# A four-layer transformer on one core: places of hand-ordered steps moved, one link cut from the maxima, first batches taken tile by tile

## The chip, the cores and the metric

One core of one Trainium2 chip. The metric is the device time of one launch in microseconds (us); lower is better. Engines: TensorE (PE; PEld is its weight load), VectorE (DVE), ScalarE (ACT), GpSimd (POOL) and SyncE (SP, which only issues transfers here). "SPq" and "ACTq" in a row is the issue of a transfer by SP or by ACT.

## The reference, cut to what matters

x has 8 batches of 512 tokens with 128 numbers each, in float32. Four layers follow each other, each of the form

```
xn = layernorm(x)
x  = x + attention_n(xn) + ffn_n(xn)
```

- Layer 0: causal attention, 16 heads of 8, and routed experts (16 experts, the 4 best for each token).
- Layer 1: linear attention with a decaying state, and routed experts (8 experts, the best one).
- Layer 2: causal attention, 16 heads of 8, and a base projection plus one of 8 adapters, chosen for each batch by the smallest of 8 reconstruction losses:

```
recon  = relu(x @ Wd1[e] + bd1[e]) @ Wd2[e] + bd2[e]     for e in 0..7
losses = mean((recon - x) ** 2)
idx    = argmin(losses)                                  one for each batch
```

- Layer 3: full attention with a relative bias, and the sum of 2 chosen experts (matmul, gelu, matmul) for each batch.

The softmax subtracts the maximum of each row of scores before the exponential.

## The kernel before, in words

x stays in SBUF. The attention layers 0, 2 and 3 run batch by batch; a batch has 4 groups of 4 heads, and a group is cut into score blocks of up to 512 columns (10 in layers 0 and 2, 16 in layer 3). A score block takes one "slot" of time. Scores are computed twice. `pe_max` (L548, mask L554) computes them once, query rows down, in a ring of three banks, and `dve_max` (L565, L571) takes the maximum of each row. At a group's last maximum a short chain on VectorE (L581 to L586) writes minus the maximum as three bfloat16 parts; `pe_max_rows` (L597) turns them into rows, `act_max_rows` (L604) copies these out of the bank, and `store_max_rows` (L533) sends them by a transfer on ACT's queue behind the q operand. Then `pe_scores` (L618, masks L624, L629) computes the scores again, keys down, with the maxima subtracted by the same matmul, so its first block of a group waits for that transfer. `act_exp` (L639), `pe_attend` (L654), `act_attended` (L662), a transposition "turn" (L668), `dve_divide` (L674, L675). Behind a batch's last group come turn_att (L683), copy_att (L688), out and add_out.

Ahead of each batch stand center, scale, norm (the layernorm), then k, q, v (L437, L434). k is split into parts on VectorE (split_k, L446 and L447; split_k_rest, L452 and L453), q on ScalarE (split_q, L463 and L465) and GpSimd (L471 to L476), v by add_v (L481). SP stores the parts (L499, L502) and spreads them over partitions in four pieces, one for each group of heads, two transfers of 288 KB each (`sp_spread`, L525 and L527). `behind_row` holds a piece back until so many rows of maxima of the batch before have landed (4 rows a batch, so 5 is the first row of the piece's own batch).

Layer 2 has beside this hidden (two matmuls, L2175), relu (L2147, ScalarE), rebuild (four steps of two matmuls each, L2182, banks r0 to r7), differ (recon minus x, L2223, VectorE), square (L2151, ScalarE, summing up a loss), loss (L2188, TensorE, waits for all 8 squares) and choose. The buffer of differences has two places, so differ 2i waits for square 2i-2. Layer 3 has hidden (L2471), gelu (L2424, ScalarE), mix and add_mix, out and add_out (L2558).

The order of work is written by hand. `lay_out` (L780) gives each step a place, in slots of its batch's first score, and sorts all steps by place; each engine takes its own steps in that one order (`take_steps`, L756), so a step that waits holds all behind it on its engine. The steps k, q, v, hidden, rebuild, loss, max_rows, turn and the like share two PSUM banks (`Turns`, L110): a bank is used in the order of the steps, and `take` (L329) waits until the step that had it before is emptied.

```
L794  ahead = LAST_MAX + (len(L.maxes) - 1 - i) * S / len(L.maxes)
L801  turn = begin - LAST_MAX + (L.rows_late if g == 1 else 0.0)
      steps += [(turn + 3.2, "max_rows", g, 0, b), ...
                (end + 5.6, "turn", g, 0, b), (end + 6.4, "divide", g, 0, b)]
```

At the start of layers 1 and 2 the first batch waits for the expert layer before it: GpSimd fetches each tile's rows of expert outputs, VectorE adds them to x (L1003 in layer 1, two tiles at a time; L987 in layer 2), then takes statistics (L1854, L376) and aggregates (L1858, L380) of all four tiles.

Of the kernel before, what the change touches and what calls it, by code (L numbers as in the profile page):

```python
# [8 lines left out]
ALU = mybir.AluOpType  # L9
# [8 lines left out]
NT = T // P  # L18
# [19 lines left out]
E3, TOP3 = 8, 2  # L38
# [112 lines left out]
def build(nc, a, out, layers=(0, 1, 2, 3)):  # L151

    stack = ExitStack()
    with stack:
# [96 lines left out]
        def attention_plan(n, causal, early, late, mx_banks, st_banks, p_ring, scale, biased=False, copies=1):  # L251
# [11 lines left out]
            L.rows_late = 0.8 if biased else 0.0  # L263
            L.behind_row = {0: 2, 1: 3, 2: 4} if biased else {2: 3, 3: 4}
# [109 lines left out]
        def dve_norm(dve, L, b):  # L374
            for t in range(NT):
# [182 lines left out]
        def dve_max(dve, L, b, g, i):  # L558
# [24 lines left out]
            link(dve, L, dve.scalar_tensor_tensor(out=L.mr[:], in0=m, scalar=-1.0, in1=nm[:, :, 0, :],  # L583
                                                  op0=ALU.mult, op1=ALU.subtract))
            link(dve, L, dve.tensor_copy(nm[:, :, 1, :], L.mr[:]))
# [194 lines left out]
        def lay_out(L, own):  # L780
# [6 lines left out]
            for n in range(NBATCH):  # L787
                b = whole(n)
                for g in range(NG):
# [11 lines left out]
                    turn = begin - LAST_MAX + (L.rows_late if g == 1 else 0.0)  # L801
# [204 lines left out]

        def dve_rows_added(dve, L, b):

            dve.wait_ge(L.got_free.sem, L.got_free.at(b, NT))
            settle(dve)  # L1010
# [86 lines left out]
        def layer0():  # L1097
# [39 lines left out]
            def own(n):  # L1137
# [5 lines left out]
                    (-40.0, "k", 0), (-39.2, "split_k", 0), (-37.6, "split_k_rest", 0),  # L1143
                    (-38.0, "q", 0), (-37.3, "split_q", 0), (-36.0, "v", 0), (-35.2, "add_v", 0)]
                choose = [
                    (-34.0, "logit", 0), (-33.2, "gate0", 0), (-32.2, "gate_exp", 0), (-31.5, "gate1", 0),
                    (-29.6, "gate2", 0), (-25.6, "rank", 0), (-24.7, "slots", 0), (-23.0, "gates", 0)]
                if n == 0:
                    choose[4:] = [(-14.0, "gate2", 0), (-10.0, "rank", 0), (-8.2, "slots", 0), (-6.4, "gates", 0)]
                if n == 1:  # L1150
# [5 lines left out]
                    (48.2, "turn_att", 0), (48.9, "copy_att", 0), (50.2, "out", 0), (51.0, "add_out", 0)]  # L1156
# [251 lines left out]
        def layer1():  # L1408
# [411 lines left out]
            def dve_prog(dve):  # L1820
# [27 lines left out]
                def center(b, _):  # L1848
                    if L.before:
                        dve_rows_added(dve, L.before, b)  # L1850
# [128 lines left out]
                def add_rows(b, p):  # L1979
                    dve_add_pair(dve, L.before, b, p)  # L1980
# [34 lines left out]
        def layer2():  # L2015
# [32 lines left out]
            def own(n):  # L2048
# [3 lines left out]
                if L.before and n:  # L2052
                    back += [(-62.0 if n > 1 else -60.0, "locate", 0)]
                return start + back + [
                    (-48.0, "center", 0), (-44.0, "scale", 0), (-42.0, "norm", 0), (-41.3, "copy_norm", 0),
                    (-40.0, "k", 0), (-39.2, "split_k", 0), (-37.6, "split_k_rest", 0),
                    (-38.0, "q", 0), (-37.3, "split_q", 0), (-36.0, "v", 0), (-35.2, "add_v", 0),
                    (-34.0, "hidden", 0), (-33.3, "relu", 0), (-32.4, "hidden", 1), (-31.7, "relu", 1)] + [
                    step for i in range(E2 // 2) for at in [-17.0 + 4.0 * (i - 1) if n == 0 and i else (-27.7, -21.9, -18.3, -11.8)[i]]
                    for step in ((at, "rebuild", i), (at + 0.7, "differ", 2 * i), (at + 1.6, "square", 2 * i),  # L2060
                                 (at + 0.8, "differ", 2 * i + 1), (at + 2.3, "square", 2 * i + 1))] + [
                    (-4.5 if n == 0 else -7.8, "loss", 0), (-3.7 if n == 0 else -7.0, "choose", 0),
                    (39.0, "a", 0), (39.7, "copy_a", 0),
                    (48.2, "turn_att", 0), (48.9, "copy_att", 0), (50.4, "out", 0), (51.4, "add_out", 0)]
# [149 lines left out]
            def dve_prog(dve):  # L2214
# [49 lines left out]
        def layer3():  # L2264
# [41 lines left out]
            def own(n):  # L2306
# [128 lines left out]
            def pe_steps(pe):  # L2435
# [291 lines left out]
```

## Time and profile before

| what | before |
|---|---|
| median of 3 runs | 2467.57 us (2463.65 to 2467.97) |
| the profiled execution | 2473.23 us |
| its span, first to last instruction | 2471.4 us |
| mean granted TensorE clock of it | 0.961 |
| TensorE busy | 2204.7 us, 89% |
| VectorE busy | 1552.6 us, 63% |
| ScalarE busy | 1251.9 us, 51% |
| GpSimd busy | 485.1 us, 20% |

The stages follow each other: layer 0's attention to 455 us, its experts to 757, layer 1's start to 790, its attention to 1192, its experts to 1322, layer 2 to about 1880 with a start of some 80 us, layer 3 to the end.

A row of a timeline gives the start, the busy time, the engine and line, the operation with what it writes and reads, and the count; in brackets stands how long that engine had been idle, and what ended the wait. A granted clock of 1.00 is 2.4 GHz, 0.50 is 1.2 GHz.

### The profile page before, as it was taken

Reading aid. Unit: us, or ns where it says so; the run is one execution under the profiler, and the core shown is the slowest. Engines: PE = TensorE matmul, PEld = TensorE weight load, DVE = VectorE, ACT = ScalarE, POOL = GpSimd, SP = SyncE. Lnnn points to the kernel's source line nnn. Section 1 sums busy time; section 2 is a strip of 40 time slices with the busy share of each in tenths; the row PEclk is TensorE's granted clock in tenths of the full one; section 3 lists DMA queues with packets and bytes.
Section 4 is the critical chain, followed back from the end, with each engine's and each line's share of the span. In section 5 each row is a group of like instructions: output and inputs, shape, how many; then the busy total and the mean of one; then the engine's idle time right before and its main releaser. Section 6 shows DMA issues by size and latency. Waiting matters only on the chain. (4 is left out here: it accounts for less than half of the span.)

```text
span 2471.4 us, 45948 instructions
## 1 busy us (share of the span) xinstructions
PE 2204.7 (89%) x15686; PEld 1368.9 (55%) x15686; DVE 1552.6 (63%) x4383; ACT 1251.9 (51%) x2385; POOL 485.1 (20%) x527
## 2 busy tenths in 40 slices
PE   5899999999994799999996899989987999999998
PEld 3555555799993467667894344444453433444343
DVE  5788888111112588887432777777776777788773
ACT  3555555555543333332233455555553666666665
POOL 3444443000004444440002111111101000111100
PEclk8999999999996799999997699999998999999999
DMA  4222222587773101110563222111131111111110
GB/s 132 93 93 88 81 85 89 162 229 223 227 227 110 32 25 30 29 30 5 165 193 87 72 65 61 59 59 59 55 90 58 35 64 62 46 63 54 50 46 15
DMA packets 142985, 213.06 MB, mean 86 GB/s; under 512 B 23416, under 2 KB 96017, under 8 KB 142753
## 3 DMA queue, kind: packets, MB, share of 16 engines
q1 hardware_dynamic: 130544, 187.68, 24.9%
q0 software_dynamic: 10240, 20.99, 2.9%
q8 instruction: 127, 2.08, 0.4%
q10 hardware_dynamic: 1968, 1.44, 0.2%
q14 instruction: 106, 0.86, 0.1%
HBM read 157.98 MB, written 50.89 MB: 85 GB/s over the span
## 5 line engine op out<-in xcount | busy, mean ns | idle before, releaser
L639 ACT ACTIVATE arena<-bank 128x512 f32<-128x512 f32 x1152 | 669.3, 599 | 488.9 <-PE bank L629 296.0
L565 DVE TENSOR_REDUCE arena<-bank 128x1 f32<-128x512 f32 (+4 forms) x1216 | 718.6, 615 | 284.9 <-PE bank L554 172.7
L548 PE MATMUL bank<-arena 125*128 125x512 bf16 (+3 forms) x1536 | 463.7, 340 | 27.1 <-DVE arena L565 15.8
L618 PE MATMUL bank<-arena 128*128 128x512 bf16 (+3 forms) x1536 | 444.5, 330 | 22.2 <-DMA arena<-arena 12.0
L654 PE MATMUL bank<-arena 128*32 128x512 f32 (+3 forms) x3072 | 317.4, 496 | 0.8 <-ACT arena L639 0.7
L618 PEld LDWEIGHTS bank<-arena 128*128 128x128 bf16 x1536 | 139.1, 99 | 274.7 <-ACT arena L639 169.0
L971 POOL DMA_INDIRECT back_rows<-sorted_out,back_now x160 | 157.9, 987 | 509.1 <-issue 221.7
L548 PEld LDWEIGHTS bank<-arena 125*128 125x128 bf16 x1536 | 144.0, 100 | 182.0 <-DVE arena L565 99.3
L1254 ACT ACTIVATE arena<-bank,arena 128x256 f32<-128x256 f32 x316 | 130.2, 470 | 145.1 <-PE bank L1304 145.1
L1399 DVE TENSOR_TENSOR arena<-bank,arena 128x256 f32<-128x256 f32 x79 | 33.6, 425 | 268.2 <-PE bank L1075 268.2
L1075 PE MATMUL bank<-arena 128*128 128x128 f32 x1632 | 198.7, 276 | 0.3 <-ACT arena L1254 0.3
L1075 PEld LDWEIGHTS bank<-arena 128*128 128x128 f32 x1632 | 190.3, 192 | 0.6 <-issue 0.5
L554 PE MATMUL bank<-mask_q,identb 128*128 128x128 bf16 (+2 forms) x704 | 178.1, 253 | 0.0
L1199 POOL DMA_INDIRECT sorted_in<-xn,arena x128 | 124.0, 968 | 196.2 <-PE bank L629 151.5
L629 PE MATMUL bank<-mask_k,identb 128*128 128x256 bf16 (+1 forms) x640 | 161.7, 253 | 0.0
L1304 PE MATMUL bank<-arena 128*128 128x256 f32 x632 | 151.5, 384 | 2.5 <-DMA arena<-in_L_ffn_w 2.0
L654 PEld LDWEIGHTS bank<-arena 128*32 128x32 f32 x3072 | 70.8, 108 | 106.1 <-issue 60.3
L1304 PEld LDWEIGHTS bank<-arena 128*128 128x128 f32 x632 | 115.0, 192 | 17.3 <-DMA arena<-in_L_ffn_w 4.5
L408 POOL TENSOR_SCALAR rstd<-mean_var 128x4 f32<-128x4 f32 x32 | 7.4, 230 | 495.5 <-DVE mean_var L380 446.7
L1654 ACT ACTIVATE arena<-bank 128x512 f32<-128x512 f32 x64 | 38.2, 597 | 129.0 <-PE bank L1717 129.0
L571 DVE CUSTOM_DVE_ANT_0 arena<-bank,arena 128x256 f32<-128x256 f32 (+1 forms) x256 | 89.0, 348 | 0.0
L1814 PE MATMUL bank<-arena 128*128 128x256 f32 x368 | 84.9, 385 | 2.3 <-DMA arena<-in_L_ffn_w 2.3
(269 smaller groups left out, 3385.4 us busy)
## 6 DMA issues: line engine op xcount, KB each, us to landing
arena<-k_parts SPq DMA_DIRECT2D x96, 288.0 KB
arena<-q_parts SPq DMA_DIRECT2D x96, 288.0 KB
arena<-in_L_ffn_w SPq DMA_DIRECT2D x79, 320.0 KB, 3.6
arena<-in_L_ffn_w SPq DMA_DIRECT2D x79, 258.0 KB, 2.8
arena<-sorted_in SPq DMA_DIRECT2D x102, 128.0 KB, 2.8
sorted_out<-arena SPq DMA_DIRECT2D x102, 128.0 KB, 3.5
arena<-in_L_ffn_w SPq DMA_DIRECT2D x23, 512.0 KB, 3.9
k_parts<-arena SPq DMA_DIRECT2D x24, 384.0 KB
```

Of the source, the lines that this page charges most:

```text
L548: ins = pe.matmul(mx[:, k * w:(k + 1) * w], Qx[0:KMAX, h, q * P:(q + 1) * P], Kx[0:KMAX, h, 0:w], start=(k == 0 or not L.causal), stop=not ...
L554: ins = pe.matmul(edge, identb[:], mask_q[:].unsqueeze(1).to_broadcast([P, n_heads, P]), start=False, stop=True, skip_group_check=True)
L565: ins = dve.reduce_max(L.mx[:, g % 2, q, heads[0]:heads[-1] + 1], mx[:, 0:w * len(heads) - far].rearrange("p (j k) -> p j k", k=w - far), ...
L618: ins = pe.matmul(st[:, c:c + w], Kx[:, h, kb * P:(kb + 1) * P], Qx[:, h, T - w:T], start=(c == 0), stop=not (L.causal or far), skip_group ...
L629: ins = pe.matmul(edge, identb[:], mask_k[:].unsqueeze(1).to_broadcast([P, len(at), P]), start=False, stop=True, skip_group_check=True)
L639: act.activation(L.probs[:, n % L.PR, 0:w], st[:, 0:w], ACT.Exp, scale=L.scale).then_inc(L.st_free.sem, 1)
L654: ins = pe.matmul(bank[2][j * VW:(j + 1) * VW, T - w:T], copy_of(L.Vx, b)[:, kb, g * HG + j, :], L.probs[:, (n + i) % L.PR, c:c + w], star ...
L971: pool.indirect_dma_start(back_rows[:, t, k, :], None, L.ys, bass.IndirectOffsetOnAxis(L.back_now[b.parity][:, r:r + 1], 0)).then_inc(L.go ...
L1075: ins = pe.matmul(bank[2 + j % 2][:, h * D:(h + 1) * D], L.hT[j % 2][:, f, h * P:(h + 1) * P], down(j, f), start=(f == 0), stop=(f == 3))
L1199: pool.indirect_dma_start(L.xs, bass.IndirectOffsetOnAxis(L.slot_now[b.parity][:, r:r + 1], 0), xn[b.parity][:, r // TOP0, :], None).then_ ...
L1254: act.activation(L.hT[j % 2][:, c, :], bank[4 + n % 4][:, c % 2 * BLK:(c % 2 + 1) * BLK], ACT.Gelu, bias=L.wbuf[j % 3][:, L.B1 + c:L.B1 + ...
L1304: ins = pe.matmul(bank[4 + n % 4][:, c % 2 * BLK:(c % 2 + 1) * BLK], L.wbuf[j % 3][:, L.W1 + c * P:L.W1 + (c + 1) * P], L.xT[j % 2][:], st ...
```

## The change

Five edits in one:

1. **The chain of maxima.** The second part of the maxima is computed straight from the maxima by one instruction on VectorE; the copy from `mr` (L585) is gone, and the instruction that writes `mr` is no longer waited for ahead of it.
2. **Pieces held.** In layer 0 piece 1 is now held until 3 rows of the batch before have landed, piece 2 until 4, piece 3 until the first row of its own batch; before, piece 2 waited for 3 and piece 3 for 4, and piece 1 for none. Layers 2 and 3 keep theirs.
3. **First batch tile by tile** in layers 1 and 2: each tile's rows are added, then its statistics and its aggregate taken, before the next tile. The steps center and norm return at once in that batch.
4. **Places in layers 0 and 2**: k a little earlier, q, v, logit and the gates, turn_att and out later; in layer 2 also center, scale, hidden, relu, the rebuilds with differ and square, loss and choose.
5. **Layer 3**: the delay of group 1's rows goes, hidden 1 and gelu 1 come ahead of hidden 0 and gelu 0, turn_att comes 0.8 slot later and out 2.4 slots later; mix names all hidden parts that it needs.

```
-            L.rows_late = 0.8 if biased else 0.0
-            L.behind_row = {0: 2, 1: 3, 2: 4} if biased else {2: 3, 3: 4}
+            L.behind_row = {0: {1: 3, 2: 4, 3: 5}, 2: {2: 3, 3: 4}, 3: {0: 2, 1: 3, 2: 4}}[n]
...
-            link(dve, L, dve.scalar_tensor_tensor(out=L.mr[:], in0=m, scalar=-1.0, in1=nm[:, :, 0, :],
+            mark(L, dve.scalar_tensor_tensor(out=L.mr[:], in0=m, scalar=-1.0, in1=nm[:, :, 0, :],
+                                             op0=ALU.mult, op1=ALU.subtract))
+            link(dve, L, dve.scalar_tensor_tensor(out=nm[:, :, 1, :], in0=m, scalar=-1.0, in1=nm[:, :, 0, :],
                                                   op0=ALU.mult, op1=ALU.subtract))
-            link(dve, L, dve.tensor_copy(nm[:, :, 1, :], L.mr[:]))
             dve.tensor_tensor(nm[:, :, 2, :], L.mr[:], nm[:, :, 1, :],
                               ALU.subtract).then_inc(L.nm_ready.sem, 1)
...
-                    turn = begin - LAST_MAX + (L.rows_late if g == 1 else 0.0)
+                    turn = begin - LAST_MAX
...
+        def dve_add_tiles_first(dve, L, after, b, p):
+            for t in (2 * p, 2 * p + 1):
+                dve.wait_ge(L.got[t].sem, L.got[t].at(b, 16 * L.K))
+                settle(dve)
+                row = x[:, b.index * NT + t, :]
+                for k in range(L.K):
+                    if k > 0:
+                        dve.wait_ge(L.add_chain.sem, L.add_chain.at(b, 3 + t * (L.K - 1) + k))
+                    r = (b.index * NT + t) * L.K + k
+                    ins = dve.scalar_tensor_tensor(out=row, in0=back_rows[:, t, k, :], scalar=L.gates[:, bass.ds(r, 1)],
+                                                   in1=row, op0=ALU.mult, op1=ALU.add)
+                    ins.then_inc(L.got_free.sem if k == L.K - 1 else L.add_chain.sem, 1)
+                dve.wait_ge(L.got_free.sem, L.got_free.at(b, t + 1))
+                settle(dve)
+                dve.bn_stats(stats[:, t, :], row).then_inc(after.stat.sem, 1)
+                dve.wait_ge(after.stat.sem, after.stat.at(b, 2 * t + 1))
+                settle(dve)
+                dve.bn_aggr(mean_var[:, t, :], stats[:, t, :]).then_inc(after.stat.sem, 1)
...
 (layer 0)
-                    (-40.0, "k", 0), (-39.2, "split_k", 0), (-37.6, "split_k_rest", 0),
-                    (-38.0, "q", 0), (-37.3, "split_q", 0), (-36.0, "v", 0), (-35.2, "add_v", 0)]
+                    (-40.2, "k", 0), (-39.4, "split_k", 0), (-37.4, "split_k_rest", 0),
+                    (-37.6, "q", 0), (-36.9, "split_q", 0), (-35.6, "v", 0), (-34.8, "add_v", 0)]
-                    (-34.0, "logit", 0), (-33.2, "gate0", 0), (-32.2, "gate_exp", 0), (-31.5, "gate1", 0),
-                    (-29.6, "gate2", 0), (-25.6, "rank", 0), (-24.7, "slots", 0), (-23.0, "gates", 0)]
+                    (-33.2, "logit", 0), (-32.4, "gate0", 0), (-31.6, "gate_exp", 0), (-30.9, "gate1", 0),
+                    (-29.4, "gate2", 0), (-25.6, "rank", 0), (-24.7, "slots", 0), (-23.0, "gates", 0)]
-                    (48.2, "turn_att", 0), (48.9, "copy_att", 0), (50.2, "out", 0), (51.0, "add_out", 0)]
+                    (49.0, "turn_att", 0), (49.7, "copy_att", 0), (51.0, "out", 0), (51.8, "add_out", 0)]
...
 (layer 2; k to add_v as in layer 0)
-                    (-48.0, "center", 0), (-44.0, "scale", 0), (-42.0, "norm", 0), (-41.3, "copy_norm", 0),
+                    (-46.5, "center", 0), (-43.4, "scale", 0), (-41.8, "norm", 0), (-41.1, "copy_norm", 0),
-                    (-34.0, "hidden", 0), (-33.3, "relu", 0), (-32.4, "hidden", 1), (-31.7, "relu", 1)] + [
-                    step for i in range(E2 // 2) for at in [-17.0 + 4.0 * (i - 1) if n == 0 and i else (-27.7, -21.9, -18.3, -11.8)[i]]
+                    (-33.4, "hidden", 0), (-32.7, "relu", 0), (-31.8, "hidden", 1), (-31.1, "relu", 1)] + [
+                    step for i in range(E2 // 2) for at in [-17.0 + 4.0 * (i - 1) if n == 0 and i else (-22.4, -20.0, -12.2, -9.8)[i]]
                     for step in ((at, "rebuild", i), (at + 0.7, "differ", 2 * i), (at + 1.6, "square", 2 * i),
                                  (at + 0.8, "differ", 2 * i + 1), (at + 2.3, "square", 2 * i + 1))] + [
-                    (-4.5 if n == 0 else -7.8, "loss", 0), (-3.7 if n == 0 else -7.0, "choose", 0),
+                    (-4.5 if n == 0 else -6.3, "loss", 0), (-3.7 if n == 0 else -5.5, "choose", 0),
-                    (48.2, "turn_att", 0), (48.9, "copy_att", 0), (50.4, "out", 0), (51.4, "add_out", 0)]
+                    (49.0, "turn_att", 0), (49.7, "copy_att", 0), (51.0, "out", 0), (51.8, "add_out", 0)]
...
 (layer 3)
-                    (40.2, "hidden", 0), (40.3, "hidden", 1), (GELU_STEP + 0.2, "gelu", 0), (GELU_STEP + 0.3, "gelu", 1),
+                    (40.2, "hidden", 1), (40.4, "hidden", 0), (GELU_STEP + 0.2, "gelu", 1), (GELU_STEP + 0.3, "gelu", 0),
-                    (72.2, "turn_att", 0), (72.9, "copy_att", 0), (74.0, "out", 0), (74.8, "add_out", 0)]
+                    (73.0, "turn_att", 0), (73.7, "copy_att", 0), (76.4, "out", 0), (77.2, "add_out", 0)]
...
-                    ready(pe, L, b, f"h{TOP3 - 1}")
+                    for k in range(TOP3):
+                        ready(pe, L, b, f"h{k}")
```

## Rows read from the trace of the kernel before

**Rows 1.** TensorE's waits over the whole span: waited for: us in total, times, longest

```profile
PE bank L683 <- DVE arena L675: 14.7, 18, 1.1
PE bank L618 <- DMA arena<-arena: 12.0, 12, 2.8
PE bank L2471 <- DVE arena L675: 7.8, 8, 1.0
PE bank L597 <- DVE arena L2223: 7.5, 7, 1.1
PE bank L597 <- DVE arena L586: 7.4, 16, 1.1
PE bank L597 <- DVE x L2558: 5.5, 7, 0.9
PE bank L597 <- ACT arena L2424: 3.5, 8, 0.8
```

**Rows 2.** Windows: us, busy (count) of PE, PEld, DVE, ACT, POOL, then PEclk, DMA, GB/s

```profile
110.00:455.00 345.00, 320.80 (x2878) 187.84 (x2879) 273.07 (x719) 201.02 (x365) 135.53 (x139) 0.99 0.26 88
1400.00:1800.00 400.00, 361.06 (x2919) 193.15 (x2920) 297.02 (x692) 238.17 (x477) 60.00 (x60) 1.00 0.20 62
```

**Rows 3.** Timeline of layer 0's first batch: start, us, line [idle before <-releaser]

```profile
78.04 0.76 ACTq L533 DMA_DIRECT2D arena<-arena  x1
84.38 0.39 PE L618 MATMUL bank<-arena 128*128 128x512 bf16 x1 [2.82 <-DMA arena<-arena]
```

**Rows 4.** Windows: the stretch behind the wait of rows 3

```profile
85.82:89.22 3.40, 3.40 (x21) 1.54 (x14) 1.99 (x8) 1.77 (x4) 0.98 (x2) 0.50 0.43 143
```

**Rows 5.** Timeline of layer 0, a later row of maxima sent alone

```profile
291.46 0.73 ACTq L533 DMA_DIRECT2D arena<-arena  x1
294.04 0.78 SPq L525 DMA_DIRECT2D arena<-k_parts  x1
```

**Rows 6.** Timeline of VectorE: end of one group's maxima

```profile
1620.80 0.17 DVE L585 CAST arena<-arena 128x16 bf16<-128x16 f32 x1
1621.01 0.17 DVE L586 TENSOR_TENSOR arena<-arena 128x16 bf16<-128x16 f32 x1
```

**Rows 7.** Timeline of layer 2: q, its split and first hidden matmul

```profile
1572.22 1.13 PE L437 MATMUL bank<-xnT,arena 128*128 128x512 f32 x2 [0.73 <-DVE arena L447]
1573.38 0.69 ACT L463 ACTIVATE arena<-bank,arena 128x512 f32<-128x512 f32 x1 [1.26 <-PE bank L437]
1579.39 1.13 PE L2175 MATMUL bank<-xnT,arena 128*128 128x512 f32 x2 [0.47 <-DVE arena L481]
```

**Rows 8.** Page, costliest groups: exponentials and maxima, count, busy us, mean ns, idle before

```profile
L639 ACT ACTIVATE arena<-bank 128x512 f32<-128x512 f32 x1152 | 669.3, 599 | 488.9 <-PE bank L629 296.0
L565 DVE TENSOR_REDUCE arena<-bank 128x1 f32<-128x512 f32 (+4 forms) x1216 | 718.6, 615 | 284.9 <-PE bank L554 172.7
```

**Rows 9.** Timeline at the start of layer 1, VectorE

```profile
782.21 2.19 DVE L1003 SCALAR_TENSOR_TENSOR x<-back_rows,gates,x 128x128 f32<-128x128 f32 x8 [6.82 <-DMA back_rows<-sorted_out,back_now]
785.67 0.38 DVE L1858 BATCH_NORM_AGGREGATE mean_var<-stats 128x2 f32<-128x6 f32 x4
```

**Rows 10.** Timeline of layer 2, TensorE: the first rebuilds of a batch

```profile
1595.99 0.66 PE L668 MATMUL bank<-ident,arena 128*128 128x128 f32 x4 [0.20 <-ACT arena L604]
1598.11 1.13 PE L2182 MATMUL bank<-arena 32*128 32x512 f32 x4 [0.35 <-DVE arena L675]
```

**Rows 11.** Chain that ended last, layer 2: the same rebuild, next batch

```profile
1658.55 1.13 PE bank L2182 x4
```

**Rows 12.** Timelines of VectorE and TensorE: end of a layer 2 batch

```profile
1613.99 1.40 DVE L2223 SCALAR_TENSOR_TENSOR arena<-bank,arena,xnT 128x512 f32<-128x512 f32 x2
1616.50 1.13 DVE L987 SCALAR_TENSOR_TENSOR x<-back_rows,gates,x 128x128 f32<-128x128 f32 x4
1617.06 0.34 PE L2188 MATMUL bank<-arena,ones 128*128 128x8 f32 x2
1620.40 0.39 PE L548 MATMUL bank<-arena 125*128 125x256 bf16 x2 [1.01 <-DVE arena L565]
```

More of the change, by code:

```diff
@@ L374, in dve_norm @@
         def dve_norm(dve, L, b):
+            if b.index == 0 and L.n == 2 and L.before:
+                return
             for t in range(NT):
@@ L1848, in center @@
                 def center(b, _):
+                    if L.before and b.index == 0:
+                        return
                     if L.before:
@@ L1979, in add_rows @@
                 def add_rows(b, p):
-                    dve_add_pair(dve, L.before, b, p)
+                    if b.index == 0:
+                        dve_add_tiles_first(dve, L.before, L, b, p)
+                    else:
+                        dve_add_pair(dve, L.before, b, p)
                 each_trip(dve, {"decay": decay, "locate": locate, "table": table, "add_rows": add_rows, "center": center, "scale": scale, "phi": phi, "logit": logit, "rank": rank, "turn_k": turn_k,
@@ L2054, in own @@
                 return start + back + [
-                    (-48.0, "center", 0), (-44.0, "scale", 0), (-42.0, "norm", 0), (-41.3, "copy_norm", 0),
-                    (-40.0, "k", 0), (-39.2, "split_k", 0), (-37.6, "split_k_rest", 0),
-                    (-38.0, "q", 0), (-37.3, "split_q", 0), (-36.0, "v", 0), (-35.2, "add_v", 0),
-                    (-34.0, "hidden", 0), (-33.3, "relu", 0), (-32.4, "hidden", 1), (-31.7, "relu", 1)] + [
-                    step for i in range(E2 // 2) for at in [-17.0 + 4.0 * (i - 1) if n == 0 and i else (-27.7, -21.9, -18.3, -11.8)[i]]
+                    (-46.5, "center", 0), (-43.4, "scale", 0), (-41.8, "norm", 0), (-41.1, "copy_norm", 0),
+                    (-40.2, "k", 0), (-39.4, "split_k", 0), (-37.4, "split_k_rest", 0),
+                    (-37.6, "q", 0), (-36.9, "split_q", 0), (-35.6, "v", 0), (-34.8, "add_v", 0),
+                    (-33.4, "hidden", 0), (-32.7, "relu", 0), (-31.8, "hidden", 1), (-31.1, "relu", 1)] + [
+                    step for i in range(E2 // 2) for at in [-17.0 + 4.0 * (i - 1) if n == 0 and i else (-22.4, -20.0, -12.2, -9.8)[i]]
                     for step in ((at, "rebuild", i), (at + 0.7, "differ", 2 * i), (at + 1.6, "square", 2 * i),
                                  (at + 0.8, "differ", 2 * i + 1), (at + 2.3, "square", 2 * i + 1))] + [
-                    (-4.5 if n == 0 else -7.8, "loss", 0), (-3.7 if n == 0 else -7.0, "choose", 0),
+                    (-4.5 if n == 0 else -6.3, "loss", 0), (-3.7 if n == 0 else -5.5, "choose", 0),
                     (39.0, "a", 0), (39.7, "copy_a", 0),
-                    (48.2, "turn_att", 0), (48.9, "copy_att", 0), (50.4, "out", 0), (51.4, "add_out", 0)]
+                    (49.0, "turn_att", 0), (49.7, "copy_att", 0), (51.0, "out", 0), (51.8, "add_out", 0)]
             lay_out(L, own)
@@ L2248, in add_rows @@
                 def add_rows(dve, L, b, _):
+                    if b.index == 0:
+                        for p in range(NT // 2):
+                            dve_add_tiles_first(dve, L.before, L, b, p)
+                        return
                     dve_add_rows(dve, L.before, b, 0)
```

## The prediction, made before any run of the changed kernel

> **What bounds the kernel now.** I read the page first (TensorE busy 89% of the span, the next engine 63%), then TensorE's waits, then the windows of the steady stretches, then the timeline at each wait. TensorE is the bound in all three softmax layers, and what can be won or lost is its idle time. In layer 2 it is busy 361.06 of 400 us, at full clock [rows 2]; a batch there takes 1658.55 − 1598.11 = 60.44 us [rows 10, 11], so 400 us hold 6.6 batches and each has (400 − 361.06)/6.6 = 5.9 us of idle time. Layer 0 leaves 24.2 idle of 345 us [rows 2]. The idle time is many short waits for one small step on VectorE, ScalarE or a transfer [rows 1], so moving places can close some and open others. A measurement of this kernel can tell about 0.2% (5 us) from no change.
>
> The sum is made against the profiled execution, 2473.23 us (span 2471.4, 1.8 around it); that is 5.7 above the median of the runs, 2467.57. I add the sum to the median.
>
> **Layer 0, pieces held: −7.1.** In its first batch the row of group 2 is sent at 78.04 and the score block that needs it starts at 84.38, after 2.82 us of waiting: 6.3 us for 12 KB, beside pieces 0 and 1 that SP issued just before [rows 3]. Sent with the queue quiet, a row released the next piece 294.04 − 291.46 = 2.6 us later [rows 5]. Behind the wait the clock is 0.50 (1.2 GHz) for 3.40 us of unbroken matmuls [rows 4], half of which is lost. Holding piece 1 until row 3 takes both pieces from in front of that row: −(2.82 + 1.7) = −4.5. Of the other eleven waits for a row, 9.2 us [rows 1], six stand in layer 0's later batches, together 2.6: I take them as gone. The rest is in layers whose pieces stay. What the hold delays: piece 1 is used by the maxima of group 1 of the next batch; released by row 3 (group 2) it lands some 7 us later and is wanted about 11 us after its release, so nothing waits for it. Behind it on SP's queue are pieces 2 and 3 and the next batch's stores, all wanted later still. Bounds: 0, if the row is slow for another reason, and −12 − 1.7, if all the waits go.
>
> The Trainium skill speaks against this edit ("DMA: Bandwidth & Descriptors", section "Queues, rings and completion order"): each DMA engine takes turns between the queue rows that it has work for, packet by packet, so a row on ACT's queue would pass SP's pieces after a packet or so, and holding them would win nothing. By that the sum would be 7.1 higher; the 6.3 us against 2.6 speak for the pieces being in the way.
>
> **Layer 0, places: −2.1.** With k 0.2 slot earlier and q 0.4 later, q's wait for split_k (0.73 in layer 2 [rows 7], the same here) falls to about 0.45. logit later: −0.5 (the same kind of wait for add_v as hidden's 0.47 [rows 7]). turn_att 0.8 slot later: its wait for divide, 14.7/18 = 0.82 [rows 1], loses about 0.4. Against that, split_q now stands behind an exponential (0.60 [rows 8]) on ScalarE and v behind split_q: v waits about 0.8. Net −0.35 in each of six batches. The gates move with logit and feed the sort, which has slack.
>
> **Chain of maxima: −1.7.** From the CAST to the next link it is 1621.01 − 1620.80 = 0.21 us [rows 6]. The chain runs 96 times, but TensorE waited for its end only 16 times (7.4 us [rows 1]); I take eight, group 0 of each batch in layer 0, as in layer 2 other steps end last. Bounds: 0 and −3.4.
>
> **First batches: −2.0.** At layer 1's start the last rows are there at 782.21, and the aggregates end at 786.05 [rows 9]. Tile by tile, only the two late tiles' adds remain: four dependent adds of 0.27 and their hops, about 1.5, then statistics and aggregate of one tile, 0.8: 784.5. −1.5, all on the path, as the layer waits there. In layer 2 the same chain loses most of it to hops: −0.5. Bounds: 0 and −4.
>
> **Layer 2, places: +23, and +2 for the clock.** For each of seven batches (the first has places of its own).
>
> What goes: the row of group 3 waited 7.5/7 = 1.07 for differ [rows 1], which moves away; the wait of the maxima ring, 1.01 [rows 12], which came from add_rows among the maxima; the row of group 0, 7.4/16 = 0.46 [rows 1]; of q's wait 0.28. Together 2.8.
>
> What comes:
> - norm, center having 1.3 slots less ahead of it: +0.5 (between 0 and 1.13, one add_rows [rows 12]).
> - v behind one exponential: +0.6 [rows 8].
> - hidden 0 no longer waits for add_v (0.47 [rows 7]), but relu 0 now stands behind an exponential, and hidden 1 waits 0.97: +0.5.
> - The first rebuild takes the bank that turn filled and divide empties. From turn to rebuild the bank needs 1598.11 − 1595.99 = 2.12 us [rows 10]; between the two in the new order stand only 1.05 us of matmuls: 1.07 against 0.35, +0.7. The second and third by the same count +0.3 and +0.5. They stand in pairs 2.4 slots apart, and four squares (0.69 each, as split_q's pass over as many numbers [rows 7]) crowd in among the exponentials, so scores of group 2 wait: +0.7.
> - The loss is the costliest. rebuild 3 now stands 3.5 slots ahead of it. Behind the rebuild's end come add_rows 1.13 and a maximum 0.62 on VectorE, both differs 1.40, then two exponentials 1.20 and the last square 0.69 on ScalarE: 5.0 us [rows 7, 8, 12]. TensorE has about 2.8 us of scores, maxima and attends in between, as I count the steps: it waits 2.3. (By the mean slot, 361.06/265 = 1.36 us, it would have 3.7, and wait 1.4.) Before, squares were long done when the loss came: it ran without waiting [rows 12].
>
> Together 6.1; net +3.3 a batch, +23. My bounds are +2 and +4 a batch, +14 and +28; nothing at all of the loss's wait is the first rival. After a wait of 2.82 the clock fell once [rows 3, 4], while no wait of layer 2 now brings it down (1.00 [rows 2]). 2.3 is between: I take +2, bounds 0 and 7 x 1.7 = 12.
>
> **Layer 3: −8.6**, seven batches. turn_att 0.8 slot later: −0.2 of 0.82. The row of group 1, 0.8 slot earlier, passes ahead of out, for whose emptying it waited 5.5/7 = 0.79 [rows 1]: −0.65. hidden waited 7.8/8 = 0.98 for divide [rows 1]; hidden 1 takes the other bank, so that goes: −0.98. But with gelu 0 last, the row of group 3, which waited 3.5/8 = 0.44 for gelu [rows 1], waits one gelu more, about 0.6 (ScalarE over 512 columns [rows 7, 8]). −1.23 a batch. Mix's further wait is for a step done some 20 slots earlier: nothing. Row 1's earlier send on ACT's queue passes no other transfer.
>
> **The sum:** −7.1 − 2.1 − 1.7 − 2.0 + 25 − 8.6 = +3.5: 2467.57 + 3.5 = 2471.
>
> **The rivals.**
> - A, faster, 2453: the wait at the loss doesn't come (add_rows and the maximum end before rebuild 3 does, so differ starts at once and the squares fit in). 7 x 2.3 + 2 = 18 less; 2445 if the rebuilds' waits come to half only as well (7 x 1.1 = 8). For it: VectorE is busy only 297 of 400 us [rows 2]. Against: five steps must each be on time, and add_rows stands right there. Chance 0.32.
> - B, slower, 2481: the mechanism is the clock at the loss in layer 2. If a wait of 2.3 us does what 2.82 did, 1.7 is lost in each of seven batches, 12 instead of 2. It decides as soon as that wait passes some value between the 1.1 that leaves the clock up now and 2.82. Chance 0.17.
> - C, slower, 2478: the pieces were not what delayed the rows; 7.1 is not won. For it the rule above, against it the rows that came in 2.6. Chance 0.10.
> - D, the change does nothing measurable because the waits only trade places inside each batch: 2468. Chance 0.05.
>
> **How the numbers follow.** My forecast has 0.36: no change, but with 0.04 of it in the slower part, for the upper bounds of the layer 2 terms. Faster is A: 0.32. Slower is B, C and that 0.04: 0.31. Same is the rest of the forecast and D: 0.37. The range reaches to A with its lower end and past B by the 5 that the bound of +28 adds to +23: 2445 to 2486. The forecast's own is 2464 to 2477.
>
> **What would show it.** In the changed profile: no wait of 2.8 us and no half clock at 84 us; rows in layer 0 that land in about 2.6 us; no CAST in the chain; aggregates of layer 1 at about 1.5 us after the last add; in layer 2 a wait of some 2.3 us at L2188 once a batch, put down to the square, and some 1.1 at the first rebuild put down to divide; the period of a batch 63.7; in layer 3 no wait at hidden, and 1.0 at the row of group 3. It is wrong if layer 2's period is below 61.5 (then A), if the clock there is below 0.98 (B), or if layer 0's rows still take over 4 us beside a held piece (C).

## The result and the profile after

The changed kernel takes 2477.52 us, median of 20 runs (2466.94 to 2481.35); the kernel before, run beside it as often, 2469.11 (2463.61 to 2474.11). The ratio is 1.0029, interval 1.0019 to 1.0038: slower by 0.3%, about 7 us. The profiled execution took 2474.94 us with a span of 2473.2, against 2473.23 and 2471.4 before, so the traces explain +1.8 of it: that of before lies 4 above its median, that of after 3 below.

A span that hardly moved hides large movements. From the starts of the same work in both timelines:

| stretch | before, us | after, us | change of its length |
|---|---|---|---|
| start to layer 1's first normalised rows on TensorE | 788.91 | 772.12 | -16.8 |
| to layer 2's first loss | 1380.50 | 1361.07 | -2.6 |
| to layer 2's last loss | 1798.13 | 1789.39 | +10.7 |
| to layer 3's first gelu | 1937.76 | 1929.01 | 0.0 |
| to layer 3's last gelu | 2438.22 | 2438.29 | +8.8 |
| to the end | 2471.4 | 2473.2 | +1.7 |

The first stretch, layer 0 with its experts and layer 1's start, won 17 us, and layers 2 and 3 gave it all back. (Line numbers have moved. TensorE: L618 is now L620, L597 is L599, L434 is L435, L683 is L685, L548 is L549, loss L2188 is L2216, rebuild L2182 is L2210. VectorE: L565 is L566, differ L2223 is L2251, add_rows L987 is L989, divide L675 is L677, the chain's end L586 is L588. ScalarE: split_q L465 is L466, square L2151 is L2179, gelu L2424 is L2456. Queues: L533 is L534, L525 is L526, L499 is L500.) The first view is TensorE's waits after (waited for: us in total, times, longest), beside [rows 1]:

```profile
PE bank L620 <- DMA arena<-arena: 19.8, 10, 4.4
PE bank L435 <- ACT arena L466: 15.1, 17, 1.4
PE bank L2216 <- ACT arena L2179: 14.4, 7, 2.3
PE bank L2210 <- DVE arena L677: 11.1, 14, 0.9
PE bank L685 <- DVE arena L677: 9.1, 12, 0.9
PE bank L599 <- ACT arena L2456: 8.1, 8, 1.4
PE bank L599 <- DVE arena L588: 4.5, 11, 1.0
```

The reader is to see three new things. The wait for a row's transfer has grown, 19.8 where it was 12.0; the loss waits for the square seven times, up to 2.3; and v waits for split_q, 17 times. What went: hidden's wait for divide, and the row's wait for differ and for add_out, are no longer there. The windows of the steady stretches (columns as in [rows 2], the last of them layer 3), and layer 3 in the kernel before:

```profile
110.00:455.00 345.00, 327.84 (x2950) 197.87 (x2951) 263.29 (x716) 208.63 (x384) 133.07 (x139) 1.00 0.29 95
1400.00:1800.00 400.00, 353.75 (x2820) 187.96 (x2821) 281.33 (x685) 231.18 (x462) 55.68 (x60) 0.98 0.18 58
1880.00:2400.00 520.00, 484.16 (x3036) 204.03 (x3035) 399.34 (x1270) 326.04 (x564) 51.33 (x63) 0.98 0.16 52
```
```profile
1880.00:2400.00 520.00, 486.30 (x3064) 203.74 (x3064) 411.09 (x1302) 327.33 (x566) 51.32 (x63) 0.99 0.16 53
```

Layer 0's matmuls fill 327.84 of 345 us where they filled 320.80 [rows 2]; the end of that window already lies in the experts now, as the last turn_att starts at 436.32 us where it started at 450.29. Layer 2's clock is 0.98 where it was 1.00 [rows 2]; layer 3's is 0.98 where it was 0.99.

**Layer 3: piece 0 meets a row.** The timeline of the changed kernel, SP's and ACT's queues and the matmul that waits:

```profile
1977.93 0.38 SPq L500 DMA_DIRECT2D k_parts<-arena  x1
1984.24 0.81 SPq L526 DMA_DIRECT2D arena<-k_parts  x1
1985.83 0.73 ACTq L534 DMA_DIRECT2D arena<-arena  x1
1992.01 0.39 PE L620 MATMUL bank<-arena 128*128 128x512 bf16 x1 [2.62 <-DMA arena<-arena]
```

SP stores the parts of the next batch at 1977.93 and issues piece 0 at 1984.24; the row of group 2 goes out 1.6 us later, and its score block starts 6.2 us after that, having waited 2.62. In the kernel before, the same two stand further apart:

```profile
1984.40 0.38 SPq L499 DMA_DIRECT2D k_parts<-arena  x1
1990.05 0.80 SPq L525 DMA_DIRECT2D arena<-k_parts  x1
1995.11 0.73 ACTq L533 DMA_DIRECT2D arena<-arena  x1
```

Piece 0 was 5.1 us ahead of the row and is now 1.6 us ahead. It starts relatively later, because SP's steps "pick" (the experts of the next batch) and the store of the finished batch wait for out, and the stores of k and q stand behind them on the same queue: out moved 2.4 slots. Six batches in a row have this wait, of 1.8 to 2.6 us, 13.5 us together.

**Layer 2: the loss.** Timelines of VectorE, ScalarE and TensorE at the end of a batch:

```profile
1476.42 1.13 DVE L989 SCALAR_TENSOR_TENSOR x<-back_rows,gates,x 128x128 f32<-128x128 f32 x4
1477.77 1.41 DVE L2251 SCALAR_TENSOR_TENSOR arena<-bank,arena,xnT 128x512 f32<-128x512 f32 x2 [0.22 <-DVE x L989]
1478.56 0.63 ACT L2179 ACTIVATE arena<-arena 128x512 f32<-128x512 f32 x1 [1.88 <-DVE arena L2251]
1479.66 0.62 ACT L2179 ACTIVATE arena<-arena 128x512 f32<-128x512 f32 x1
1480.52 0.57 PE L2216 MATMUL bank<-arena,ones 128*128 128x8 f32 x2 [2.26 <-ACT arena L2179]
```

The windows behind it and behind the next batch's loss, two us each (columns as in [rows 2]):

```profile
1480.00:1482.00 2.00, 1.48 (x8) 1.16 (x9) 1.90 (x9) 1.56 (x5) 0.00 (x0) 0.60 0.00 0
1484.00:1486.00 2.00, 2.00 (x20) 0.97 (x12) 1.54 (x5) 0.96 (x2) 0.58 (x1) 1.00 0.00 0
1543.00:1545.00 2.00, 2.00 (x22) 1.39 (x26) 1.82 (x9) 1.89 (x5) 0.00 (x0) 1.00 0.00 0
```

add_rows, then both differs, then the squares with an exponential between, and the loss 2.26 us late. Behind this one the clock fell (0.60 in the two us from 1480, 1.00 again from 1484); behind the next, after a wait of 2.25, it did not. Of six such waits of 2.25 or 2.26 us four were followed by a fall to half clock.

### The profile page after: what moved, and what is told of

Read it like the earlier page. It is cut to its first block and busy times, and to the rows that moved or that the text cites. A ratio compares the mean times of both kernels' runs of the same rounds, so it can differ in the third digit from the quotient of the medians.

```text
span 2473.2 us, 45965 instructions
## 1 busy us (share of the span) xinstructions
PE 2205.5 (89%) x15686; PEld 1367.2 (55%) x15686; DVE 1532.9 (62%) x4383; ACT 1252.8 (51%) x2385; POOL 479.7 (19%) x527
## 5 line engine op out<-in xcount | busy, mean ns | idle before, releaser
L566 DVE TENSOR_REDUCE arena<-bank 128x1 f32<-128x512 f32 (+4 forms) x1216 | 719.6, 614 | 308.1 <-PE bank L555 186.7
L549 PE MATMUL bank<-arena 125*128 125x512 bf16 (+3 forms) x1536 | 464.2, 340 | 18.6 <-DVE arena L566 7.7
L620 PE MATMUL bank<-arena 128*128 128x512 bf16 (+3 forms) x1536 | 446.3, 332 | 32.4 <-DMA arena<-arena 19.8
L656 PE MATMUL bank<-arena 128*32 128x512 f32 (+3 forms) x3072 | 324.5, 505 | 0.8 <-ACT arena L641 0.7
L620 PEld LDWEIGHTS bank<-arena 128*128 128x128 bf16 x1536 | 138.9, 99 | 284.2 <-ACT arena L641 175.7
L549 PEld LDWEIGHTS bank<-arena 125*128 125x128 bf16 x1536 | 144.3, 100 | 178.9 <-DVE arena L566 83.1
```

Source lines behind the costliest of these rows:

```text
L549: ins = pe.matmul(mx[:, k * w:(k + 1) * w], Qx[0:KMAX, h, q * P:(q + 1) * P], Kx[0:KMAX, h, 0:w], start=(k == 0 or not L.causal), stop=not ...
L566: ins = dve.reduce_max(L.mx[:, g % 2, q, heads[0]:heads[-1] + 1], mx[:, 0:w * len(heads) - far].rearrange("p (j k) -> p j k", k=w - far), ...
L620: ins = pe.matmul(st[:, c:c + w], Kx[:, h, kb * P:(kb + 1) * P], Qx[:, h, T - w:T], start=(c == 0), stop=not (L.causal or far), skip_group ...
L656: ins = pe.matmul(bank[2][j * VW:(j + 1) * VW, T - w:T], copy_of(L.Vx, b)[:, kb, g * HG + j, :], L.probs[:, (n + i) % L.PR, c:c + w], star ...
```

## The experiments

Every kernel below was timed in five rounds beside the kernel before. Periods are one batch, from the timelines: layer 0 by the starts of turn_att (the sixth less the first, over 5), layer 2 by those of its loss (the seventh less the second, over 5), layer 3 by those of its gelu (the seventh less the first, over 6).

| kernel | median, us | before beside it | ratio (95%) | period L0 | L2 | L3 |
|---|---|---|---|---|---|---|
| before | 2469.11 | | 1 | 49.90 | 60.44 | 72.08 |
| changed | 2477.52 | 2469.11 | 1.0029 (1.0019 to 1.0038) | 48.30 | 62.17 | 73.75 |
| l3_out_back | 2465.85 | 2468.47 | 0.9991 (0.9980 to 1.0003) | | | 72.14 |
| l3_piece0_held | 2455.56 | 2468.47 | 0.9946 (0.9930 to 0.9962) | | | 70.51 |
| l2_add_rows_later | 2470.54 | 2468.47 | 1.0007 (0.9996 to 1.0019) | | 61.83 | |
| l2_loss_mended | 2472.96 | 2471.89 | 1.0003 (0.9991 to 1.0014) | | 61.85 | |
| l2_places_back | 2460.84 | 2468.47 | 0.9968 (0.9957 to 0.9980) | | 59.77 | |
| l0_pieces_free | 2490.26 | 2467.85 | 1.0094 (1.0077 to 1.0110) | 50.90 | | |
| l0_places_back | 2478.20 | 2467.85 | 1.0051 (1.0036 to 1.0066) | 49.16 | | |
| chain_back | 2474.46 | 2467.85 | 1.0032 (1.0018 to 1.0045) | | | |
| tiles_back | 2476.17 | 2467.85 | 1.0026 (1.0012 to 1.0039) | | | |
| best1 | 2439.70 | 2471.89 | 0.9866 (0.9852 to 0.9880) | | 59.79 | 70.78 |
| best2 | 2435.44 | 2471.89 | 0.9856 (0.9841 to 0.9871) | | 59.80 | 69.96 |
| l2_front_moved | 2441.64 | 2470.38 | 0.9880 (0.9863 to 0.9897) | | 60.41 | |

### Layer 3: which edit makes the row late

l3_out_back:

```
-  (73.0, "turn_att", 0), (73.7, "copy_att", 0), (76.4, "out", 0), (77.2, "add_out", 0)]
+  (73.0, "turn_att", 0), (73.7, "copy_att", 0), (74.0, "out", 0), (74.8, "add_out", 0)]
```

> The changed kernel with layer 3's out and add_out back at 74.0 and 74.8. Theory S (SP's queue): out 2.4 slots later keeps SP's pick, and behind it the stores and piece 0 of the next batch, 2.7 us longer, so piece 0 meets the row of group 2; then here the seven waits of 1.8 to 2.6 us at the first block of group 2 go, and the falls of the clock behind them; the row of group 1 may wait some 0.5 to 0.8 us a batch for add_out again. Time 2464 to 2469, against 2477.5 of the changed kernel. Rival R (rows): the wait comes from group 1's row being sent 0.8 slot earlier or from hidden 1 ahead of hidden 0; then the waits of about 2.4 us stay and the time is 2476 to 2482.

l3_piece0_held:

```
-  L.behind_row = {0: {1: 3, 2: 4, 3: 5}, 2: {2: 3, 3: 4}, 3: {0: 2, 1: 3, 2: 4}}[n]
+  L.behind_row = {0: {1: 3, 2: 4, 3: 5}, 2: {2: 3, 3: 4}, 3: {0: 3, 1: 3, 2: 4}}[n]
```

> The changed kernel with piece 0 of layer 3 held until 3 rows of the batch before have landed (2 before), so that it cannot meet the row of group 2; out stays at 76.4. Theory S: the row of group 2 then lands in about 2.6 us, the seven waits of 1.8 to 2.6 us go with the clock's falls, about -17: 2460 to 2463. Rival R: the row is slow for another reason than piece 0, the waits stay: 2476 to 2480. A third way: piece 0 comes too late for the maxima of the next batch's group 0, which would show as a wait for a transfer at the maxima of 1 us or more a batch: 2470 and more.

Queues of l3_out_back, and its wait for add_out:

```profile
1975.52 0.81 SPq L526 DMA_DIRECT2D arena<-k_parts  x1
1981.19 0.73 ACTq L534 DMA_DIRECT2D arena<-arena  x1
```
```profile
PE bank L599 <- DVE x L2591: 11.1, 7, 1.7
```

Queues of l3_piece0_held:

```profile
1985.85 0.73 ACTq L534 DMA_DIRECT2D arena<-arena  x1
1988.07 0.81 SPq L526 DMA_DIRECT2D arena<-k_parts  x1
```

Both speak for theory S. With out back, piece 0 is 5.7 us ahead of the row again and the waits at group 2 (six, not the seven of the expectations) are gone, at the price of 11.1/7 = 1.6 a batch for add_out (more than the 0.8 expected): the ratio falls by 0.4%, some 9 us. With out left and the piece held, the row lands 2.2 us after its issue (piece 0, released by it, is issued at 1988.07), no wait takes its place, and the gain is 0.8%, 20 us; the period, 70.51, is 1.6 below that of before. The maxima did not miss the later piece. Rival R is out: rows_late and the order of hidden are the changed ones in both.

### Layer 2: places, loss, VectorE

l2_places_back puts back every place of layer 2 (cut at the `...`):

```
-  (-46.5, "center", 0), (-43.4, "scale", 0), (-41.8, "norm", 0), (-41.1, "copy_norm", 0),
+  (-48.0, "center", 0), (-44.0, "scale", 0), (-42.0, "norm", 0), (-41.3, "copy_norm", 0),
...
-  (-22.4, -20.0, -12.2, -9.8)[i]
+  (-27.7, -21.9, -18.3, -11.8)[i]
...
```

> The changed kernel with all of layer 2's places as before (the other edits stay). If the places are what costs layer 2 its 61.9 us a batch, the period comes back to 60.44 or a little less (the chain of maxima is a link shorter), the clock there to 1.00: -10 to -13, 2464 to 2468. If another edit (the chain, the first batch) costs it, the period stays near 61.9 and the time near 2477.

l2_add_rows_later:

```
-  back = [(-49.5, "add_rows", 0)] if L.before else []
+  back = [(-48.8, "add_rows", 0)] if L.before else []
```

> The changed kernel with layer 2's add_rows moved from -49.5 to -48.8, behind differ 6 and 7 instead of ahead of them. Theory D (VectorE's order): the wait at the loss, 2.25 us a batch, falls by add_rows' 1.13 to 1.1, and the clock no longer falls behind it: -8 to -11, 2466 to 2470; norm may wait up to 0.5 more. Rival E: the exponentials ahead of the last square on ScalarE set the end, the wait stays at 2.0 to 2.3 and the time at 2475 to 2479.

l2_loss_mended has that edit and

```
-  (-4.5 if n == 0 else -6.3, "loss", 0), (-3.7 if n == 0 else -5.5, "choose", 0),
+  (-4.5 if n == 0 else -5.5, "loss", 0), (-3.7 if n == 0 else -5.0, "choose", 0),
```

> The changed kernel with layer 2's add_rows behind differ 6 and 7 (-48.8) and the loss at -5.5 (choose -5.0) in place of -6.3. Theory of the prediction: the wait at the loss, 2.25 us a batch, and its clock make up most of what layer 2 loses; it falls below 0.4, -16 to -18, 2459 to 2462, near the 2460.8 of all places as before. Rival: the wait moves to other steps (row of group 0, maxima ring, norm): 2466 and more, with these waits longer by a microsecond a batch.

The places are what costs layer 2 its time: put back, its period is 59.77 and the gain 0.6%, 15 us. That period is 0.67 below the 60.44 of the kernel before, and of the five edits only the chain of maxima still acts in these batches. The waits that read VectorE's results shrank with it; the row of group 3 behind differ, 7.5 in [rows 1], has now

```profile
PE bank L599 <- DVE arena L2251: 5.5, 7, 0.8
```

So beside the old places the shorter chain is worth 0.67 a batch in layer 2, near 5 us in all, where the prediction gave it nothing. Beside the changed places little of it is left: in batches behind which the clock stayed up, chain_back (below) has 62.04 against 61.90.

But my account of which wait costs it fell. With add_rows behind the differs the wait at the loss shrank from 14.4 to 6.3 us in all, as theory D said, and the period only from 62.17 to 61.83; most of that is the clock, which no longer falls, as batches of the changed kernel without a fall took 61.90. With the loss later too, the wait at the loss is gone altogether and the period is the same, 61.85. The waits of l2_loss_mended, then of the changed kernel, where TensorE waits for a bank of the maxima's ring:

```profile
PE bank L549 <- DVE arena L566: 18.0, 32, 1.0
```
```profile
PE bank L549 <- DVE arena L566: 7.7, 11, 1.0
```

18.0 us over 32 waits where it was 7.7 over 11. Each of six batches of layer 2 has two new ones, 0.80 and 0.67 us (nine of 0.16 are in layer 3): two thirds of the 2.25 at the loss moved to the maxima. The rival of that run was right. By these waits VectorE is what is late there, with add_rows, two differs, the chain and the statistics in a few microseconds, and TensorE meets it at the next step that needs VectorE.

l2_front_moved splits the places: on the best version below, layer 2's first half (center to relu, with turn_att and out) as changed, its rebuilds, differs, squares, loss and choose as before.

> As the kernel with both repairs and gelu 0 first (2435.4, layer 2's period 59.8), but with the changed places for layer 2's first half (center to relu, turn_att, out) and those of before only for rebuild, differ, square, loss and choose. Theory V (the moved rebuilds crowd differ 6 and 7 onto VectorE beside add_rows and center at the batch's end): the second half costs nearly all, period 59.8 to 60.3, 2435 to 2439. Rival F: the first half (v behind an exponential, hidden behind relu, norm) costs it, waits of 2.8 against 1.7 a batch: period 60.8 to 61.3, 2442 to 2446.

Period 60.41, between V's 60.3 and F's 60.8, and 2441.6. So against 59.80 with all places back, the first half costs 0.6 of the 2.1 us a batch (61.90 less 59.80, without falls of the clock), and the rebuilds with loss the other 1.5 or so. V holds for the greater part, not for nearly all.

### Layer 0: pieces and places

l0_pieces_free:

```
-  L.behind_row = {0: {1: 3, 2: 4, 3: 5}, 2: {2: 3, 3: 4}, 3: {0: 2, 1: 3, 2: 4}}[n]
+  L.behind_row = {0: {2: 3, 3: 4}, 2: {2: 3, 3: 4}, 3: {0: 2, 1: 3, 2: 4}}[n]
```

> The changed kernel with layer 0's pieces released as before (piece 1 free, piece 2 at row 3, piece 3 at row 4). Theory of the prediction: the rows of layer 0 meet the pieces again; the wait of 2.8 us and the half clock of the first batch come back, and about 0.4 us of waits in each later batch: +7, 2484. Rival C (pieces were not in the way, the places moved the rows): no wait over 1 us comes back, 2476 to 2479.

l0_places_back:

```
-  (-40.2, "k", 0), (-39.4, "split_k", 0), (-37.4, "split_k_rest", 0),
-  (-37.6, "q", 0), (-36.9, "split_q", 0), (-35.6, "v", 0), (-34.8, "add_v", 0)]
+  (-40.0, "k", 0), (-39.2, "split_k", 0), (-37.6, "split_k_rest", 0),
+  (-38.0, "q", 0), (-37.3, "split_q", 0), (-36.0, "v", 0), (-35.2, "add_v", 0)]
...
```

> The changed kernel with layer 0's places as before (pieces stay held). The prediction's term: +2.1, 2479 to 2480. The trace of the changed kernel has layer 0's batch 1.65 us shorter, of which the held pieces explain 0.4 and the chain 0.1; if the places explain the rest, +7, 2484. Waits at logit (0.47) and at turn_att (0.54) come back, v's (0.74) goes.

Waits for a row in l0_pieces_free, and the queues and the waiting matmul of its second batch:

```profile
PE bank L620 <- DMA arena<-arena: 31.4, 17, 4.8
```
```profile
179.96 0.73 ACTq L534 DMA_DIRECT2D arena<-arena  x1
185.13 0.77 SPq L526 DMA_DIRECT2D arena<-k_parts  x1
185.16 0.39 PE L620 MATMUL bank<-arena 128*128 128x512 bf16 x1 [1.69 <-DMA arena<-arena]
```

The changed kernel at the same row:

```profile
176.02 0.73 ACTq L534 DMA_DIRECT2D arena<-arena  x1
178.22 0.77 SPq L526 DMA_DIRECT2D arena<-k_parts  x1
```

Freed, the row takes 5.2 us and TensorE waits 1.69; held, it lands in 2.2, when piece 1 is issued. The hold is worth 0.65%, 16 us, more than twice the 7 that the prediction took from the waits of the kernel before: with the moved places and free pieces, the rows meet the pieces in every later batch for 1.4 to 2.3 us instead of 0.4. By the periods, the hold without the places takes layer 0's batch from 49.90 to 49.16, the places without the hold lengthen it to 50.90, and both together make it 48.30 (the chain is in all three, 0.1 of it). So the places gain only behind the hold. By time l0_places_back is 0.2% above the changed kernel, with intervals that touch. The waits at logit (0.47) and turn_att (0.62) came back and v's (0.74) went, as expected.

The first batch did not do what either expectation said. The wait of 2.8 us [rows 3] did not come back in l0_pieces_free, where that row waits 0.17, and it did not go in l0_places_back:

```profile
71.25 0.79 SPq L526 DMA_DIRECT2D arena<-k_parts  x1
74.10 0.76 ACTq L534 DMA_DIRECT2D arena<-arena  x1
79.78 0.39 PE L620 MATMUL bank<-arena 128*128 128x512 bf16 x1 [2.17 <-DMA arena<-arena]
```

The hold takes piece 1 from in front of this row, but not piece 0, which in layer 0 nothing holds. Whether piece 0 is in the way hangs on the batch's first row, and on a piece that the hold does not reach: piece 3 of the same batch. The changed kernel, piece 3 and the first row:

```profile
50.78 0.77 SPq L526 DMA_DIRECT2D arena<-k_parts  x1
52.72 1.36 ACTq L534 DMA_DIRECT2D arena<-arena  x1
59.95 0.61 PE L620 MATMUL bank<-arena 128*128 128x512 bf16 x1 [4.40 <-DMA arena<-arena]
```

l3_out_back, whose layer 0 is that of the changed kernel; first row and piece 3, then piece 0 of the next batch, the row of group 2 and its score block:

```profile
52.83 1.36 ACTq L534 DMA_DIRECT2D arena<-arena  x1
53.23 0.77 SPq L526 DMA_DIRECT2D arena<-k_parts  x1
71.22 0.79 SPq L526 DMA_DIRECT2D arena<-k_parts  x1
75.03 0.76 ACTq L534 DMA_DIRECT2D arena<-arena  x1
79.98 0.39 PE L620 MATMUL bank<-arena 128*128 128x512 bf16 x1 [1.43 <-DMA arena<-arena]
```

In the fourteen traces, the first row did not wait where it left ahead of piece 3 (two); it waited 1.6 to 2.6 us where it left 0.3 to 0.6 us behind the first of piece 3's two transfers (five), and 4.4 to 5.5 us where it left 1.4 to 2.4 us behind it, with both issued (seven; l0_pieces_free is one, with 4.82). A late first row also delays the row of group 2: in the changed kernel that row leaves 10.9 us behind piece 0 and does not wait. What sets the order of first row and piece 3 stays open; it is not the edits alone, as kernels with the same layer 0 differ in it: the first turn_att starts between 113.7 and 118.9 us in them, and at 120.48 before. So one trace of each kernel can't price the hold or the places in the first batch.

### The chain and the first batches

chain_back:

```
-  mark(L, dve.scalar_tensor_tensor(out=L.mr[:], in0=m, scalar=-1.0, in1=nm[:, :, 0, :],
-                                   op0=ALU.mult, op1=ALU.subtract))
-  link(dve, L, dve.scalar_tensor_tensor(out=nm[:, :, 1, :], in0=m, scalar=-1.0, in1=nm[:, :, 0, :],
+  link(dve, L, dve.scalar_tensor_tensor(out=L.mr[:], in0=m, scalar=-1.0, in1=nm[:, :, 0, :],
                                         op0=ALU.mult, op1=ALU.subtract))
+  link(dve, L, dve.tensor_copy(nm[:, :, 1, :], L.mr[:]))
```

> The changed kernel with the chain of maxima as before (the copy from mr back). The prediction's term: one link of 0.21 us at the row of group 0 in eight batches, +1.7, 2479 (0 to +3.4). A rival: the chain is also on the path where VectorE is late for other steps in layers 2 and 3, then +5 to +10.

tiles_back takes out the early returns and the calls of `dve_add_tiles_first`.

> The changed kernel with the first batches' rows added and their statistics taken as before. The prediction's term: +1.5 at layer 1's start and +0.5 at layer 2's, 2479.5; in the trace the step from the last rows' landing to the end of the aggregates in layer 1 is 3.8 us again. Rival: the tiles end no earlier, 0.

Neither can be told from the changed kernel by time. The traces show the tiles at layer 1 at the size expected, and the chain in layer 0 too. VectorE at layer 1's start, first changed, then with the tiles as before:

```profile
766.99 1.51 DVE L1020 SCALAR_TENSOR_TENSOR x<-back_rows,gates,x 128x128 f32<-128x128 f32 x4 [2.36 <-DMA back_rows<-sorted_out,back_now]
769.08 0.18 DVE L1028 BATCH_NORM_AGGREGATE mean_var<-stats 128x2 f32<-128x6 f32 x1
```
```profile
767.67 2.19 DVE L1003 SCALAR_TENSOR_TENSOR x<-back_rows,gates,x 128x128 f32<-128x128 f32 x8 [6.65 <-DMA back_rows<-sorted_out,back_now]
771.14 0.38 DVE L1879 BATCH_NORM_AGGREGATE mean_var<-stats 128x2 f32<-128x6 f32 x4
```

From the last rows' landing to the last aggregate 769.26 - 766.99 = 2.27 us, against 771.52 - 767.67 = 3.85: 1.6 won. For the chain, the row of group 0 in layer 0 waits 0.30 instead of 0.42 a batch, and the period there is 48.43 with the old chain against 48.30.

### The two repairs together

best1 is the changed kernel with layer 2's places back and layer 3's piece 0 held; best2 has in addition

```
-  ... (GELU_STEP + 0.2, "gelu", 1), (GELU_STEP + 0.3, "gelu", 0),
+  ... (GELU_STEP + 0.2, "gelu", 0), (GELU_STEP + 0.3, "gelu", 1),
```

> The changed kernel with layer 2's places as before and layer 3's piece 0 held until 3 rows have landed. If the two repairs are independent, their gains add up: 2477.5 - 16.7 - 21.9 = 2439 (2435 to 2443), layer 2's period 59.8 and layer 3's 70.5. If the earlier end of layer 2 brings layer 3 into new waits, 2445 and more.

> As the kernel before it in this list (layer 2's places as before, layer 3's piece 0 held), and gelu 0 ahead of gelu 1 again, hidden 1 still ahead of hidden 0. Theory G: the row of group 3 waits for the gelu that empties its bank, and that is gelu 0: its wait of 0.96 falls to 0.4, -4 against the one without, 2435. Rival: gelu 1 last holds the other bank's next step, the wait moves there, 0.

2439.7 and 2435.4: the gains add up. In best2 the row of group 3 waits 3.5 us in all where it waited 8.1, the size of [rows 1] again:

```profile
PE bank L599 <- ACT arena L2456: 3.5, 8, 0.8
```

best2 beats the kernel before by 1.4% and the changed one by 1.7%. The step from best1 to best2 is not clear of the noise by time alone (0.9866 and 0.9856); layer 3's period shows it, 69.96 against 70.78. Of best1's six batches one took 72.09, because the clock fell in it, with no wait of TensorE above 1 us; the other five took 70.47 to 70.74, against 69.91 to 70.20.

## Why the prediction was right or wrong

The forecast was "no change", 2471, with 2445 to 2486 around it; measured were 2477.5 and a small loss. It lies in the range, but by luck: layer 3 came out some 17 us worse than forecast, layer 2 some 14 better and layer 0 some 3 better, and these errors cancel.

- **Layer 3, -8.6 forecast, +8.8 in the stretch from first to last gelu: wrong in sign.** Each wait that the prediction named moved as it said: turn_att 0.98 to 0.76, the row of group 1 no longer waits for out, hidden no longer for divide, the row of group 3 from 0.38 to 0.96. With the piece held, 72.08 goes to 70.51, -1.6 a batch against -1.23 forecast. The step that failed is the one on the queues: the prediction looked at ACT's queue alone ("passes no other transfer") and did not follow who waits for out on SP. Behind pick and the stores on that queue stands piece 0, and it now runs beside a row, which waits 1.8 to 2.6 us for it.
- **Layer 2, places +23: right in sign, too large.** The period grew by 1.7 a batch where 3.3 was taken, chain and clock included, and putting the places back gains 15 us against the changed kernel. The four waits that were to go went, 3.0 a batch for 2.8, and 0.4 more at turn. Of what was to come, the loss (2.25 for 2.3) and v (0.74 for 0.6) have about the sizes given; the mis-sized terms are the rebuilds with the scores of group 2, 1.5 more than before where 2.2 was taken, hidden (0.24 for 0.5) and norm (0.34 for 0.5): 5.1 in place of 6.1. And the price put on the loss was wrong as a cause: take its wait away and the period stays, as the wait turns up at the maxima. So rival A, which took the loss's wait for 18 us, would have been wrong even where its condition holds.
- **The clock, +2, rival B at +12: near the value by luck.** It fell behind four of six waits at the loss, where the +2 allowed for about one, and a fall cost some 0.4 us (periods of 62.3 to 62.4 among those of 61.9), not the 1.7 of the prediction. In l3_piece0_held and l3_out_back, with the same layer 2, such waits brought it down three times and twice. So no value of the wait decides, as rival B had it: the same 2.25 us went either way.
- **Layer 0, -10.9: the size near, two readings wrong.** The last turn_att starts 14.0 us earlier, 4.0 of it by the first one's start. Later rows land in 2.2 us and wait no more, logit's wait went, v's came. But "takes both pieces from in front of that row" failed: piece 0 stays, and costs 2.17 in l0_places_back and 1.43 in l3_out_back. And of the waits that the prediction put "in layers whose pieces stay", 1.59 and 1.16 stand in layer 0's first batch; the first of them, behind that batch's own piece 3, grew to 4.40. So the term of -4.5 is not shown. The saving beyond (1.6 a later batch for 0.94 forecast) is not all in waits that the trace lists: over four steady batches TensorE's idle time fell from 11.0 to 6.5 us, 1.1 a batch. What the other 0.5 is stays open.
- **Rival C** is out: a piece beside it makes a row take 5.2 to 6.2 us, a held piece 2.2. What the Trainium skill's page "DMA: Bandwidth & Descriptors" says in "Queues, rings and completion order", that an engine takes turns between queue rows by packets, does not let a small transfer through undelayed here, 6.2 us against 2.2; the measurement decides.
- **Chain and tiles, -1.7 and -2.0.** The tiles gave 1.6 at layer 1's start, as forecast, and nothing at layer 2's, where 0.5 was given: from the start of the third tile's add to the last aggregate 2.20 us, against 2.15 in tiles_back. The chain gave 0.12 a batch in layer 0. That "in layer 2 other steps end last" failed: there it is worth 0.67 a batch beside the old places, 0.14 beside the changed ones. By time both are too small to tell.

## What to carry to other kernels

When a step moves, follow every queue that waits for it and read what stands behind the waiting instruction there, up to the next transfer: here a step of TensorE moved by 2.4 slots sent a bulk transfer, some steps down SP's queue, into a small one. In layer 3 a small transfer on the critical path was better protected by holding the bulk ones until it had landed (0.8%) than by going back to times that miss them (0.4%), and in layer 0 the hold is what made moved places a gain. Ask of each hold which transfers it does not reach: piece 0 and the first batch's own pieces stayed in the way. And a wait taken away is a gain only if the engine that it waited for is not late for the next step as well: compare the period, not the wait.

## What the runs showed of the hardware

A 12 KB row sent 1.6 us after a piece of 576 KB in two transfers, on another queue, took 6.2 us to be used, and 2.2 us alone. In the first batch its wait grew with what had been issued ahead of it: none with the piece behind it, 1.6 to 2.6 us behind one transfer, 4.4 to 5.5 behind both. A wait of 2.25 us on TensorE was followed by a fall of the granted clock to 0.50 in four of six batches of the same kernel, and in one batch of best1 the clock fell with no wait above 1 us.
